# Cross attention's running maxima cut into pieces of 512 keys instead of quarters of 401: one change to a decoder layer on one Trainium2 core

## What was changed

Cross attention's maxima are computed over chunks of 512 keys (0 to 511, 512 to 1023, 1024 to 1535) and the last 65 keys apart. For every head and query tile there are three pieces of 512 keys; the last 65 keys of four query tiles make one part (four matmuls of 65 columns beside each other in one bank). That is 48 + 4 parts, thus 26 items for a block. A DVE reduction of 1024 elements now gives two partial maxima (one for each bank, reduced along the innermost axis) where it gave one over both; the two items with the last keys are one reduction of 2 x 4 x 65 elements to eight partial maxima. `nm_part` holds four partials for each query tile and head in place of two. Self attention keeps 32 items of the same two matmuls, with the new form of the reduction. The steps ahead of the first unit are `items + LEAD + 1` (39 in cross attention, 45 in self attention, the last without an item), and `Late.FIRST`, the step of the first query projection, goes from 5 to 0 in cross attention and from 5 to 6 in self attention. The wait for all key tiles becomes a wait for each piece's keys in block 0.

```diff
-            FIRST = ITEMS + LEAD - 3 * QUERIES - 3
+                self.steps = items + LEAD + 1
+                self.FIRST = self.steps - 3 * self.QUERIES - 3
...
-        nm_part = sb("nm_part", [P, 2, GRP, 4, 2])
+        nm_part = sb("nm_part", [P, 2, GRP, 4, 4])
...
-                self.width = -(-keys // 4)
-                self.starts = [min(i * self.width, keys - self.width) for i in range(4)]
+                self.chunks, self.rest = keys // 512, keys % 512
+                self.items = 2 * 4 * self.chunks + (2 if self.rest else 0)
...
-            def item(self, n):
-                return (1, 0, 3, 2)[n % 4], n % ITEMS // 16, n // 4 % 4
+            def part(self, p):
+                p = p % (2 * self.items)
+                if p >= 16 * self.chunks:
+                    return (1, 3, 0, 2)[p % 4], [(qt, 512 * self.chunks, self.rest, self.rest * qt) for qt in range(GRP)]
+                turn, qt = p // (4 * GRP), p // 4 % GRP
+                odd, at = p % 4 < 2, turn * 2 + p % 2
+                return (1 if odd else 0) + 2 * (at // self.chunks), [(qt, 512 * (at % self.chunks), 512, 0)]
...
             def maximum(n, part):          # PE
-                k0 = at.starts[2 * c + part]
-                last = pe.matmul(m_tile[slot % 2][:, part * 512:part * 512 + at.width], q_op[rows, pair, at_q:at_q + P],
-                                 k_op[rows, pair, k0:k0 + at.width], start=True, stop=True, tile_position=(SLOT * (a % 2), 0))
+                for qt, k0, width, place in pieces:
+                    at_q = b // 4 * QG + qt * P
+                    if b == 0:
+                        pe.wait_ge(at.keys.s["kop"], -(-(k0 + width) // P))
+                    last = pe.matmul(m_tile[slot % 2][:, part * 512 + place:part * 512 + place + width], q_op[rows, pair, at_q:at_q + P],
+                                     k_op[rows, pair, k0:k0 + width], start=True, stop=True, tile_position=(SLOT * (a % 2), 0))
...
             def maximum(n):                # DVE
-                dve.tensor_reduce(nm_part[:, b % 2, qt, a, c:c + 1],
-                                  m_tile[slot % 2][:, :].rearrange("p (h k) -> p h k", h=2)[:, :, 0:at.width],
-                                  AX.XY, ALU.max, negate=True).then_inc(z["m_free"], 1)
+                if n % at.items < 8 * at.chunks:
+                    partials = nm_part[:, b % 2, :, :, :].rearrange("p q a c -> p (q a c)")
+                    dve.tensor_reduce(partials[:, first:second + 1:second - first], banks, AX.X, ALU.max, negate=True).then_inc(z["m_free"], 1)
+                else:
+                    a = at.part(2 * n)[0]
+                    dve.tensor_reduce(nm_part[:, b % 2, :, a % 2:4:2, at.chunks].rearrange("p q a -> p a q"),
+                                      banks[:, :, 0:GRP * at.rest].rearrange("p h (q k) -> p h q k", q=GRP),
+                                      AX.X, ALU.max, negate=True).then_inc(z["m_free"], 1)
```

More of the change, by code:

```diff
@@ L629, in late_scalar @@
             z = lt.s
-            for n in range(ITEMS + LEAD):
+            for n in range(lt.steps):
                 if (j := lt.query_at(n)) is not None:
@@ L699, in __init__ @@
                 self.n = len(self.tiles)
-                self.width = -(-keys // 4)
-                self.starts = [min(i * self.width, keys - self.width) for i in range(4)]
+                self.chunks, self.rest = keys // 512, keys % 512
+                self.items = 2 * 4 * self.chunks + (2 if self.rest else 0)
+                assert self.items + LEAD + 1 == late.steps
                 self.s = {n: ctx.enter_context(nc.semaphore(f"{name}_{n}")) for n in (
                     "m_ready", "m_free", "nm", "nm_T", "q_max", "score", "exp", "pv", "o_sb", "recip")}
-                self.item_slot, self.result_slot, at = {n: n for n in range(ITEMS + LEAD)}, {}, ITEMS + LEAD
+                self.item_slot, self.result_slot, at = {n: n for n in range(self.items + LEAD)}, {}, self.items + LEAD
                 self.turn_slot, self.row_slot = {}, {}
@@ L732, in parts_at @@
             def parts_at(self, b, kt):
-                low, high = (min(2 * (ITEMS + LEAD) + 2 * ITEMS * (self.n * b + k) // self.n, 2 * ITEMS * BLOCKS) for k in (kt, kt + 1))
+                low, high = (min(2 * (self.items + LEAD) + 2 * self.items * (self.n * b + k) // self.n, 2 * self.items * BLOCKS) for k in (kt, kt + 1))
                 return range(low, high)
@@ L745, in result_after, with partial @@
                 return b > 0 and kt == whole[0]
-            def item(self, n):
-                return (1, 0, 3, 2)[n % 4], n % ITEMS // 16, n // 4 % 4
+            def part(self, p):
[5 more added lines that the diff above has]
+                return (1 if odd else 0) + 2 * (at // self.chunks), [(qt, 512 * (at % self.chunks), 512, 0)]
+            def partial(self, p):
+                a, pieces = self.part(p)
+                qt, k0 = pieces[0][0:2]
+                return (qt * 4 + a) * 4 + k0 // 512
             def heads_at(self, b, kt):
-                halves = [self.item(p // 2)[0] % 2 for p in self.parts_at(b, kt)][:4]
+                halves = [self.part(p)[0] % 2 for p in self.parts_at(b, kt)][:4]
                 if sorted(halves) != [0, 0, 1, 1]:
@@ L762, in maximum @@
             def maximum(n, part):
-                b, (a, c, qt), slot = n // ITEMS, at.item(n), at.item_slot[n]
+                b, (a, pieces), slot = n // at.items, at.part(2 * n + part), at.item_slot[n]
                 if part == 0 and slot >= 2:
                     pe.wait_ge(z["m_free"], slot - 1)
-                rows, pair, at_q = slice(SLOT * (a % 2), SLOT * (a % 2) + MROW), b % 4 * 2 + a // 2, b // 4 * QG + qt * P
-                k0 = at.starts[2 * c + part]
-                last = pe.matmul(m_tile[slot % 2][:, part * 512:part * 512 + at.width], q_op[rows, pair, at_q:at_q + P],
-                                 k_op[rows, pair, k0:k0 + at.width], start=True, stop=True, tile_position=(SLOT * (a % 2), 0))
+                rows, pair = slice(SLOT * (a % 2), SLOT * (a % 2) + MROW), b % 4 * 2 + a // 2
+                for qt, k0, width, place in pieces:
[4 more added lines that the diff above has]
+                                     k_op[rows, pair, k0:k0 + width], start=True, stop=True, tile_position=(SLOT * (a % 2), 0))
                 if part == 1:
@@ L817, in turn_sums @@
                 last.then_inc(z["m_ready"], 1)
-            for n in range(ITEMS + LEAD):
-                if at.item(n)[1] == 1 and n < ITEMS:
-                    pe.wait_ge(at.keys.s["kop"], at.n)
+            for n in range(at.items + LEAD):
                 maximum(n, 0)
@@ L824, in attention_tensor @@
                 late_tensor(pe, at.late, n)
+            late_tensor(pe, at.late, at.items + LEAD)
             late_tensor_done(pe, at.late)
@@ L880, in maximum @@
             def maximum(n):
-                b, (a, c, qt), slot = n // ITEMS, at.item(n), at.item_slot[n]
+                b, slot, (first, second) = n // at.items, at.item_slot[n], (at.partial(2 * n + part) for part in range(2))
+                banks = m_tile[slot % 2][:, :].rearrange("p (h k) -> p h k", h=2)
                 dve.wait_ge(z["m_ready"], slot + 1)
-                dve.tensor_reduce(nm_part[:, b % 2, qt, a, c:c + 1],
-                                  m_tile[slot % 2][:, :].rearrange("p (h k) -> p h k", h=2)[:, :, 0:at.width],
-                                  AX.XY, ALU.max, negate=True).then_inc(z["m_free"], 1)
-                if n % ITEMS == ITEMS - 1:
+                if n % at.items < 8 * at.chunks:
[6 more added lines that the diff above has]
+                                      AX.X, ALU.max, negate=True).then_inc(z["m_free"], 1)
+                if n % at.items == at.items - 1:
                     dve.wait_ge(z["m_free"], slot + 1)
-                    dve.tensor_reduce(nm[:, b % 2, :, 0:4], nm_part[:, b % 2, :, :, :], AX.X, ALU.min).then_inc(z["nm"], 1)
+                    dve.tensor_reduce(nm[:, b % 2, :, 0:4], nm_part[:, b % 2, :, :, 0:at.chunks + (1 if at.rest else 0)], AX.X, ALU.min).then_inc(z["nm"], 1)
                     dve.wait_ge(z["nm"], b + 1)
```

9 lines of the change are left out of this document (3 added, 6 removed).

## What the kernel has to compute

```python
def _L0_xattn_ref(q, k, v, ...):            # q: 2048 tokens, k = v = ctx: 1601 tokens
    qh, kh, vh = ...                        # 16 heads of D = 16
    attn = softmax(einsum('bhqd,bhkd->bhqk', qh, kh) * D ** -0.5, axis=-1)
    out = einsum('bhqk,bhkd->bhqd', attn, vh)
    return out... @ Wo.T + bo

def _L0_ffn_ref(src, ...):                  # src: 2048 tokens, keys are the same 2048
    probs = softmax(einsum('bqhd,bkhd->bhqk', q, k) * D ** -0.5, axis=-1)
    ...
x = x + attn(layernorm(x)); x = x + xattn(layernorm(x), ctx, ctx); x = x + ffn(layernorm(x))
```

## The kernel as it stood

| what | value |
|---|---|
| three timed runs | 1690.34, 1691.4, 1697.38 us; median 1691.4 us |
| the profiled execution | 1694.64 us, its span in the trace 1692.9 us |
| mean granted TensorE clock over it | 0.974 |
| busy share: PE, DVE, ACT | 94%, 82%, 74% |
| cross attention, first item to last result | about 164 to 764 us |
| self attention's first item | 845 us |

### Its profile

The page is one execution under the profiler, slowest core; times in us unless marked ns, Lnnn a source line. Parts: engine busy times, 40 slices in busy tenths (PEclk is TensorE's granted clock), DMA queues, the critical chain, the costliest instruction groups (busy, mean ns, idle before and its releaser), DMA issues.

```text
span 1692.9 us, 35395 instructions
## 1 busy us (share of the span) xinstructions
PE 1588.1 (94%) x14142; PEld 661.7 (39%) x14142; DVE 1384.1 (82%) x2012; ACT 1251.5 (74%) x2426; POOL 173.1 (10%) x206
## 2 busy tenths in 40 slices
PE   7977899999999999997899999999999999998997
PEld 6855422222222222225542222222222222337996
DVE  5755889999999999905589999999999999785654
ACT  1135488888888888884537999999999999874563
POOL 2102510000000000000146000000000000002443
PEclk9989989999999999989988999999999999998999
DMA  6000000000000000000000300000000001122111
GB/s 168 0 22 18 1 1 2 1 2 2 2 1 2 1 1 2 2 1 1 1 1 1 113 2 2 1 2 2 2 1 2 2 1 52 51 62 63 57 54 34
DMA packets 34135, 31.20 MB, mean 18 GB/s; under 512 B 10812, under 2 KB 30846, under 8 KB 33982
## 3 DMA queue, kind: packets, MB, share of 16 engines
q1 hardware_dynamic: 31246, 21.99, 4.6%
q0 software_dynamic: 2736, 7.08, 1.4%
HBM read 22.63 MB, written 6.68 MB: 17 GB/s over the span
## 4 chain that ended last, share of the span: by engine, by line
PE 72%; DVE 19%; ACT 5%; issue 2%; SPq 1%; DMA 0%; POOLq 0%; DVEq 0%
PE bank L791 22%; PE bank L780 16%; DVE nm_part L883 15%; PE s_pair L768 11%; PE s_pair L1265 4%; PE bank L1289 4%; ACT p_arena L872 2%; PE s_pair L188 2%; PE bank L587 2%; PE bank L607 1%; PE s_pair L816 1%; ACT o_sb L862 1%; PE bank L178 1%; PE s_pair L370 1%; PE bank L370 1%
## 5 line engine op out<-in xcount | busy, mean ns | idle before, releaser
L883 DVE TENSOR_REDUCE nm_part<-s_pair 128x1 f32<-128x802 f32 (+1 forms) x1024 | 1072.1, 1101 | 72.7 <-PE s_pair L768 68.0
L872 ACT ACTIVATE p_arena<-bank 128x512 f32<-128x512 f32 (+1 forms) x1856 | 1006.0, 596 | 145.5 <-PE bank L780 122.3
L791 PE MATMUL bank<-p_arena,v_aug 128*32 128x256 f32 (+1 forms) x7424 | 599.6, 395 | 14.9 <-ACT o_sb L862 12.2
L768 PE MATMUL s_pair<-x_and_k,q_arena 48*128 48x401 f16 (+1 forms) x2048 | 591.4, 363 | 13.8 <-DVE nm_part L883 13.2
L780 PE MATMUL bank<-q_arena,x_and_k 49*128 49x512 f16 (+1 forms) x1856 | 570.1, 387 | 4.4 <-issue 2.5
L791 PEld LDWEIGHTS bank<-p_arena,v_aug 128*32 128x32 f32 (+1 forms) x7424 | 147.9, 108 | 358.3 <-ACT p_arena L872 263.6
L780 PEld LDWEIGHTS bank<-q_arena,x_and_k 49*128 49x128 f16 (+1 forms) x1856 | 122.6, 94 | 323.4 <-ACT p_arena L872 289.6
L768 PEld LDWEIGHTS s_pair<-x_and_k,q_arena 48*128 48x128 f16 x2048 | 126.3, 94 | 181.6 <-DVE nm_part L883 117.7
L1192 POOL DMA_INDIRECT x_and_k<-x_rows,attn_tok x19 | 23.1, 1214 | 657.0 <-DVE attn_tok L1436 607.1
L1265 PE MATMUL s_pair<-q_arena 128*128 128x128 f32 x608 | 72.9, 279 | 4.1 <-issue 2.1
L1265 PEld LDWEIGHTS s_pair<-q_arena 128*128 128x128 f32 x608 | 72.2, 196 | 5.4 <-issue 2.4
(11 more groups left out here) (266 smaller groups left out, 1183.1 us busy)
## 6 DMA issues: line engine op xcount, KB each, us to landing
q_arena<-nm_T SPq DMA_DIRECT2D x512, 0.2 KB
x_and_k<-in_L_ffn_W SPq DMA_DIRECT2D x4, 1024.0 KB, 5.5
v_aug<-in_L_ffn_W SPq DMA_DIRECT2D x8, 512.0 KB, 6.0
res_rows<-x_and_k SPq DMA_DIRECT2D x1, 2048.0 KB, 8.7
x_rows<-src_sb SPq DMA_DIRECT2D x4, 512.0 KB, 2.9
x_and_k<-in_x SPq DMA_DIRECT2D x1, 1536.0 KB, 10.8
p_arena<-in_ctx SPq DMA_DIRECT2D x12, 128.0 KB, 2.0
q_arena<-in_L_attn_W_qkv SPq DMA_DIRECT2D x1, 768.0 KB, 5.6
```

The lines of the kernel that those rows point to most:

```text
L768: last = pe.matmul(m_tile[slot % 2][:, part * 512:part * 512 + at.width], q_op[rows, pair, at_q:at_q + P], k_op[rows, pair, k0:k0 + at.wid ...
L791: last = pe.matmul(o_bank[32 * a:32 * a + 32, low:low + width], v_aug[0:m, kt, b % 4 * 4 + a, :], at.prob(4 * unit + i)[0:m, low:low + wid ...
L872: act.activation(at.prob(k)[0:m, :], score_bank[k % 3][0:m, :], ACT.Exp, scale=SCALE).then_inc(z["exp"], 1)
L883: dve.tensor_reduce(nm_part[:, b % 2, qt, a, c:c + 1], m_tile[slot % 2][:, :].rearrange("p (h k) -> p h k", h=2)[:, :, 0:at.width], AX.XY, ...
```

## A guess before measuring

Cross attention was bound by PE's written order, DVE a close second. Terms -64.6 + 2.3 - 2 + 1 = -63.3 against 1694.6 give 1631.3, or 1628 us at the median; forecast 1618 to 1640, wider range 1617 to 1651.

## On the chip

Run time went down by 3.7%.

The changed kernel takes 1628.53 us (median of four runs, 1625.85 to 1647.42) where the kernel before took 1694.39 (1690.34 to 1697.5) on the same chip: ratio 0.9628, 95% interval 0.9565 to 0.9691. The forecast was 1628. The four runs spread over 21.6 us, so the agreement within 1 us is better than the measurement can tell. The profiled execution took 1625.85 us, its span is 1624.1 where it was 1692.9: 68.8 us less. I read that against the 63.3 that the forecast's sum gives.

What follows compares the result with a forecast made beforehand.

Steps and rivals of the forecast that it cites:

- What bounds: Cross attention before the change: bound by PE's written order, with DVE a second, close limit; block 34.4 us.
- the third maximum: Half units of cross attention before: a maximum with no score beside it, costing 0.36 us including a wait for DVE.
- Units: Cross attention units with maxima: block falls from 34.44 to 30.2 us over 14.54 blocks, -64.6 us.
- PE's sum of 29.8: PE's time for a changed cross attention block: 26 half units of 1.11 us plus stalls of 0.58 and 0.44.
- DVE's price for 520 elements: DVE's two reductions with the last keys in a cross attention block: taken as 0.63 us each.
- Units without maxima: Cross attention units without maxima: 19 instead of 17.9, at four exponentials of 0.53 us each, +2.3 us.
- Short matmuls: The 65-column matmuls for the last keys: hidden beside a score, costed at nothing, 0.1 us a block inside the 30.2.
- Rival 1: Short matmuls load their weights in the open: +1.4 us a block, +20 us, 1648 us; chance 0.10.
- Rival 2: PE and DVE don't cover each other in cross attention: block 31.5 us, +19 us, 1647 us; chance 0.14.
- Rival 4: The change doesn't remove what bounds; DVE's saving alone remains, about 1 us a block, 1676 us; chance 0.03.
- Rival 3: The two-output 1024-element reduction is dearer; at 0.10 us each the time is 1718 us; chance 0.04.
- Steps ahead: Items before cross attention's first score: from 49.0 to 47 us, -2 us, between -5 and +1.

Runs made afterwards that it cites:

- e4: The kernel before, but DVE's reductions in cross attention read 300 of the 401 columns of each bank: 1674.49 us, block 31.90 us.
- e1: The changed kernel, but each cross attention unit's fourth part of the maxima stands alone behind the sums: 1697.95 us, block 34.92 us.
- e3: The changed kernel, but DVE's long reductions in cross attention read 300 of 512 columns of each bank: 1637.61 us, block 29.87 us.
- e5: The changed kernel with each of the four short matmuls of a part issued twice: 1626.38 us, block 30.40 us.
- e2_clash: The changed kernel, but each cross attention score uses the same half of PE's rows as the maximum behind it: 2253.63 us, blocks 73.77 us.
- e7_clash_some: The changed kernel, but scores share PE's row half with the maximum behind them in cross attention blocks 3, 7, 11 and 15 only: 1746.97 us.
- e6: The changed kernel, but cross attention's first query projection stays at item 5, adding five steps without items: 1634.74 us, steps ahead 53.3 us.

## Review

### Why the prediction was right, point by point

*What bounds.* PE's order and DVE's time bound cross attention together. The forecast's words (PE's written order, DVE a second, close limit) say a little less than its price for the third maximum, which held both: with DVE reading less the block kept 31.90 of its 34.44 us (e4), and with DVE's work unchanged the order alone brought it back to 34.92 (e1). The forecast's split of the third maximum's 0.36 us into its own 0.19 and a wait of the same size is what e4 measured: 0.18 to 0.24 of wait, 0.17 to 0.20 of its own.

*Units.* 30.2 us forecast, 30.31 measured. PE's sum of 29.8 is e3's 29.87. DVE's price for 520 elements was estimated as 0.63 us from start to start; it lasts 0.70, and 0.73 pass from the second one's start to DVE's next instruction (289.93 to 290.66), so it is up to 0.1 dearer. The forecast put DVE's wait before the first item behind the short ones; it lies between the two short ones. The term was -64.6 and came to -61.5: 14.54 x 0.11 = 1.6 by the period, and the start took 3.6 us in place of 2.1. PE ran at a granted clock of 0.50 from 212 to 221 us there, but at 0.50 to 0.55 from 213 to 221 in the kernel before too, so the cause of these 1.5 us stays open.

*Units without maxima.* +2.3 forecast, -0.9 measured: the clock in the kernel before, above.

*Short matmuls.* Costed at nothing, and 0.056 us taken for each from rows with 128 columns. They are 0.03 apart, so the margin was wider than the forecast's. Rival 1 is excluded for these matmuls by e5: weight loads of 0.094 us lie hidden behind matmuls in the same rows. The rule of the Trainium skill that the prediction weighed (page "TensorE: Matmul & The Clock Gate", Part 3, "What overlaps and what doesn't": a weight load overlaps running matmuls only when its row group is another one) isn't what this trace shows; the measurement decides.

*Rival 2* took part of its case: between the two short reductions DVE waits 0.35 us, and the block is 0.44 above PE's; its 31.5 us didn't come. *Rival 4* (DVE's saving alone remains, about 1 us a block) is out by the period, 4.1 us shorter, and by e1. *Rival 3* is out by 1215 against 1213 ns; the end of the maxima reads 64 elements in 220 ns, 34 more than before, the 0.03 of the forecast.

*Steps ahead.* -2 forecast, -3.4 measured; cycles of three items with a projection took 3.52 us, as taken from self attention. What the sum added for the 13th value tile and the last turned tile was 3.5 us; by the same sum 2.0 remain for them (45.6 - 44.6 + 1.0), and no run tells the two apart.

*The sum.* It came out within 6 us of the profiled execution. The term of the units was 3.1 us too favourable and that of the units without maxima 3.2 too unfavourable, so these two cancel by luck, and 4.3 us lie behind the attentions, where the change does nothing. The mechanism was right; that 1628 and the median are only 0.5 us apart is luck.

### What to carry to other kernels

Where matmuls in disjoint rows of the array run side by side, count the places beside the long ones and cut the small work into just as many pieces: a 28% wider matmul with a neighbour was cheaper than a narrow one alone, which pays its own time and then a wait on the double buffer. Before tuning further, give the next engine less work in an experiment: it shows the floor (29.87 us a block here, 0.44 below) for the price of one run. Steps that feed a chain over several engines belong at the start of a stretch that shrinks.

### What the runs showed of the hardware

- A kernel whose matmuls merely stopped running in pairs, with PE shown busy 50 of 50 us, didn't have the full clock: granted 0.50 through nearly all of cross attention (e2_clash). In e7_clash_some the clock fell to 0.50 in two of the blocks with that order, while a third block with the same order kept 1.00.
- Matmuls in one half of the rows didn't wait for an earlier one in the other half. In a half unit with the last keys the kernel issues a score, four short maxima, the second score and four more. Seven of the eight short ones are recorded as starting before the second score, 0.03 us apart from 288.13 on, and the score at 288.35, 0.22 us behind the first score in its own half.
- The same instructions ahead of self attention ran at either level. Windows of the changed kernel and of e3_short_reads, both with the steps that compute self attention's first maxima:

```profile
800.00:820.00 20.00, 20.00 (x107) 10.06 (x105) 16.84 (x15) 10.11 (x19) 11.89 (x20) 1.00 0.00 1
```

```profile
800.00:820.00 20.00, 20.00 (x54) 9.42 (x54) 9.77 (x8) 4.74 (x10) 6.59 (x11) 0.50 0.00 1
```

  From the first item to the end of block 0's maxima it took 46.9 us in the one and 72.4 in the other: 25.5 us, more than a third of what the change gained. PE is shown busy 20 of 20 us in both. The same stretch took 46.8 us in the kernel before, 46.3 to 49.1 in e1, e2, e5 and e6, 70.5 in e7 and 72.3 in e4: two groups, though no edit touches this stretch. So a single whole time of this program can't be read closer than some 25 us, and the periods of a block are the safer measure. What decides between the levels stays open; the changed kernel's run at 1647.42 us had a mean granted clock of 0.964, the one at 1625.85 had 0.98, so the spread of its runs may be this stretch.
